# Layer norm statistics of the Mamba layers: from VectorE's batch norm instructions to two accumulating passes on ScalarE

## What was changed

The mean and the variance of the head residual are no longer taken by VectorE (`bn_stats`, `bn_aggr`). ScalarE sums the four tiles at place -16, each with one accumulating activation; GpSimd turns the sums into negated means at place -15; ScalarE sums the squares of the differences at place -6; GpSimd's chain for the standard deviation moves from place -8 to -6. All units, the first two included, now go this way.

```diff
-    STATS_AT, AGGR_AT, GATE_AT = -10, -7, 2
-    SCALARS_AT, DTX_AT = -8, 12
+    STATS_AT, AGGR_AT, GATE_AT = -16, -6, 2
+    SCALARS_AT, DTX_AT = -6, 12
+    MEAN_AT = -15
...
             @block.scalar
             def _(act):
+                def sums(v):
+                    act.wait_ge(rh_loaded, 16 * v + 16)
+                    act.wait_ge(hscal, 4 * v)
+                    for t in range(CT):
+                        ins = nc.scalar.activation(h_out[:, t, :], r_head[:, t, :], ACT.Identity,
+                                                   accum_out=h_sum[:, t:t + 1])
+                    ins.then_inc(hsum_done, 1)
+
+                def squares(v):
+                    act.wait_ge(hsum_done, v + 1)
+                    act.wait_ge(hscal, 4 * v + 1)
+                    for t in range(CT):
+                        ins = nc.scalar.activation(h_out[:, t, :], r_head[:, t, :], ACT.Square,
+                                                   bias=h_nm[:, t:t + 1], accum_out=h_sq[:, t:t + 1])
+                    ins.then_inc(hsq_done, 1)
...
+                        if p == STATS_AT:
+                            sums(v)
+                        if p == AGGR_AT:
+                            squares(v)
...
             @block.vector
-                def statistics(v):
-                    dve.wait_ge(rh_loaded, 16 * v + 16)
-                    for t in range(CT):
-                        ins = v_.bn_stats(hstat[:, t, :], r_head[:, t, :])
-                    ins.then_inc(hst_done, 1)
-
-                def aggregate(v):
-                    own_wait(dve, spare_d, hst_done, v + 1)
-                    own_wait(dve, spare_d, hscal, 4 * v)
-                    for t in range(CT):
-                        ins = v_.bn_aggr(hmv[:, t, :], hstat[:, t, :])
-                    ins.then_inc(hmv_ready, 1)
...
             @block.gpsimd
+                def norm_mean(v):
+                    own_wait(pool, spare_p, hsum_done, v + 1)
+                    own_wait(pool, spare_p, hscal, 4 * v)
+                    ch = Chain(pool, hscal, 4 * v)
+                    ch.step(g_.tensor_scalar(h_nm[:], h_sum[:], -1.0 / D, None, ALU.mult))
+
                 def norm_scalars(v):
-                    own_wait(pool, spare_p, hmv_ready, v + 1)
+                    own_wait(pool, spare_p, hsq_done, v + 1)
                     own_wait(pool, spare_p, xn_done, v)
-                    ch = Chain(pool, hscal, 4 * v)
-                    ch.step(g_.tensor_scalar(h_ve[:], hmv[:, :, 1], EPS, None, ALU.add))
-                    ch.step(g_.tensor_scalar(h_nm[:], hmv[:, :, 0], -1.0, None, ALU.mult))
+                    ch = Chain(pool, hscal, 4 * v + 1)
+                    ch.step(g_.tensor_scalar(h_ve[:], h_sq[:], 1.0 / D, EPS, ALU.mult, ALU.add))
```

More of the change, by code:

```diff
@@ L1039, in emit_attention @@
         r_tail = sb("r_tail", [P, CT, D])
-        hstat = sb("hstat", [P, CT, 6])
-        hmv = sb("hmv", [P, CT, 2])
+        h_sum = sb("h_sum", [P, CT])
+        h_sq = sb("h_sq", [P, CT])
+        h_out = sb("h_out", [P, CT, D])
         h_ve = sb("h_ve", [P, CT])
@@ L1080, in emit_attention @@
         bc_stored = sem("bc_stored")
-        hst_done = sem("hst_done")
-        hmv_ready = sem("hmv_ready")
+        hsum_done = sem("hsum_done")
+        hsq_done = sem("hsq_done")
         hscal = sem("hscal")
@@ L1403, in pieces @@
                         gate(v - 2, q)
[L1404 to L1408, removed]
                 def body(u, par, layer):
@@ L1444, in _ @@
                 v_.memset(one[:], 1.0).then_inc(zero_pads, 1)
[L1445 to L1448, removed]
                 start(pieces)
@@ L1490, in pieces @@
                             make_dtx(v, q)
-                        if p == SCALARS_AT and over(v, 2):
+                        if p == MEAN_AT:
+                            norm_mean(v)
+                        if p == SCALARS_AT:
                             norm_scalars(v)
@@ L1504, in _ @@
                 pool.sem_inc(h_times_c, RC)
-                norm_scalars(0)
-                norm_scalars(1)
                 start(pieces)
```

## What the kernel has to compute

```python
x = x + 0.5 * ffn(layernorm(x))
x = x + attn(layernorm(x))        # the two layers below
x = x + 0.5 * ffn(layernorm(x))

def attn(x, ...):                 # x: (16, 512, 128), float32
    for i in range(2):
        h = layernorm(x, ln_w[i], ln_b[i])     # mean and variance over the 128 features
        h = mamba(h, ...)                      # conv, silu, dt = softplus(...), then for 16 states:
        x = h + x                              #   h_t = exp(dt*A)*h_{t-1} + dt*x*B_t ;  y_t = sum_n h_t*C_t
    return layernorm(x, norm_f_w, norm_f_b)
```

## Baseline

| what | us |
|---|---|
| median of 3 runs (lowest, highest) | 3015.29 (3010.79, 3017.77) |
| the profiled execution, its span | 3013.62, 3011.8 |
| VectorE busy in 1000 to 1400 us | 397.44 |
| GpSimd busy in 1000 to 1400 us | 385.62 |
| TensorE busy in 1000 to 1400 us | 332.90 |
| ScalarE busy in 1000 to 1400 us | 294.85 |
| GpSimd's norm chain of two neighbouring units starts at | 1199.97 and 1252.55 |
| four 128x128 statistics on VectorE (L1384), from the first's start to the last's end | 0.85 |
| four aggregates on VectorE (L1391), likewise | 0.36 |

### Its profile

The page is one execution under the profiler, slowest core; times in us unless marked ns, Lnnn a source line. Parts: engine busy times, 40 slices in busy tenths (PEclk is TensorE's granted clock), DMA queues, the critical chain, the costliest instruction groups (busy, mean ns, idle before and its releaser), DMA issues. The chain is left out here.

```text
span 3011.8 us, 42438 instructions
## 1 busy us (share of the span) xinstructions
PE 2133.2 (71%) x11440; PEld 1512.8 (50%) x11440; DVE 2168.0 (72%) x3886; ACT 1582.3 (53%) x2423; POOL 2291.8 (76%) x1431
## 2 busy tenths in 40 slices
PE   2126999427888888878888888888888522199990
PEld 2124777304555555555555555555555422177770
DVE  6351222347999999999999999999999788412214
ACT  2122333247767677776767777676776234133330
POOL 2573666427999999999999999999999636646661
PEclk9999999758999999999999999989999655599995
DMA  8703444345565556556555655655555322044444
GB/s 310 218 30 97 110 108 115 117 152 164 168 184 174 177 171 181 178 169 181 177 181 172 181 171 161 184 168 174 167 171 179 124 99 88 20 104 111 107 98 173
DMA packets 330644, 452.90 MB, mean 150 GB/s; under 512 B 47584, under 2 KB 171153, under 8 KB 328288
## 3 DMA queue, kind: packets, MB, share of 16 engines
q1 hardware_dynamic: 297120, 420.75, 46.7%
q0 software_dynamic: 30720, 24.63, 3.0%
q10 hardware_dynamic: 2688, 6.29, 0.6%
HBM read 375.18 MB, written 88.83 MB: 154 GB/s over the span
## 5 line engine op out<-in xcount | busy, mean ns | idle before, releaser
L1499 POOL TENSOR_TENSOR Hst<-Hst,Cb 128x1024 f32<-128x1024 f32 x512 | 1197.5, 2364 | 29.6 <-DVE Hst L1428 23.8
L1428 DVE TENSOR_TENSOR_SCAN Hst<-dA,DBX 128x512 f32<-128x512 f32 x768 | 892.2, 1204 | 8.8 <-ACT dA L1359 8.8
L1631 PE MATMUL Y_a<-ident,Hst 128*128 128x128 f32 x4096 | 545.3, 287 | 93.0 <-POOL Hst L1499 92.9
L778 POOL DMA_INDIRECT y_rows<-ye,rows_out x320 | 392.4, 1226 | 259.0 <-DVE ye L752 178.7
L1631 PEld LDWEIGHTS Y_a<-ident,Hst 128*128 128x128 f32 x4096 | 486.4, 148 | 194.2 <-POOL Hst L1499 115.0
L1422 DVE TENSOR_TENSOR DBX<-DTX,Bb 128x512 f32<-128x512 f32 x768 | 488.9, 683 | 43.6 <-ACT DTX L1308 31.0
L1359 ACT ACTIVATE dA<-dt,lt 128x511 f32<-128x511 f32 x768 | 488.9, 710 | 12.0 <-ACT dblT L1273 11.2
L566 POOL DMA_INDIRECT xe_slots<-xn,sidx x256 | 255.8, 999 | 207.4 <-issue 124.4
L723 ACT ACTIVATE hT<-H,b 128x615 f32<-128x615 f32 x256 | 197.9, 773 | 385.8 <-PE H L703 385.7
L1315 ACT ACTIVATE DBX<-dt,lt 128x512 f32<-128x512 f32 x256 | 177.1, 692 | 293.2 <-DVE Hst L1428 293.2
L688 PE MATMUL Y<-w,hT 128*128 128x128 f32 (+1 forms) x2560 | 318.0, 276 | 2.1 <-DVE ye L752 2.1
(11 more groups left out here) (150 smaller groups left out, 2772.7 us busy)
## 6 DMA issues: line engine op xcount, KB each, us to landing
Cb<-bc_rows SPq DMA_DIRECT2D x512, 256.0 KB, 3.7
Bb<-bc_rows SPq DMA_DIRECT2D x384, 256.0 KB, 3.5
w<-in_w SPq DMA_DIRECT2D x128, 256.0 KB, 3.4
Bs<-bc_rows SPq DMA_DIRECT2D x128, 256.0 KB, 5.1
xe_slots<-empty SPq DMA_DIRECT2D x10, 1983.4 KB, 31.7
xe<-xe_slots SPq DMA_DIRECT2D x64, 258.0 KB
yk<-y_rows SPq DMA_DIRECT2D x32, 512.0 KB, 5.2
y_rows<-zeros SPq DMA_DIRECT2D x8, 1024.0 KB, 22.0
```

What stands on the lines that cost most here:

```text
L778: nc.gpsimd.indirect_dma_start(out=y_rows, in_=ye[0:n, q, s, :], in_offset=None, out_offset=bass.IndirectOffsetOnAxis(ap=rows_out[0:n, q, ...
L1428: v_.tensor_tensor_scan(H[:, n % RH, h, :], dA[:, m % RA, h, :], DBX[:, h, :], 0.0, ALU.mult, ALU.add).then_inc(scanned, 1)
L1499: g_.tensor_tensor(H[:, n % RH], H[:, n % RH], Cb[:, s, :].unsqueeze(1).to_broadcast([P, EH, L]), ALU.mult).then_inc(h_times_c, 1)
L1631: ins = mm(Y[:, t, h * P:(h + 1) * P], H[:, n % RH, h, t * P:(t + 1) * P], ident[:], is_transpose=True, start=False, stop=(n == NST - 1 an ...
```

## Expected

VectorE was taken to bound the layers, GpSimd following closely. A 1.6 us wait less 1.03 us saved gives 0.6 us a unit, about 18 us over 32 units: 3032 us, range 2998 to 3066.

## On the chip

Slower: a run takes 0.88% more time than it did.

The kernel after the change took 3042.56 us (3041.05 to 3045.16), the kernel before 3016.53 us on the same chip: ratio 1.0088, 95% interval 1.0069 to 1.0107. It is slower by some 26 us, inside the predicted range and some 11 us above the predicted time.

The account below looks back on a forecast made before the run.

Parts of the forecast that it names:

- VectorE bounds the layers, and loses 1.03 us of work a unit: Layers: VectorE busy 397.44 of 400 us; removing statistics (0.76 us) and aggregates (about 0.27) saves about 33 us over 32 units.
- A pass costs ScalarE 2.2 us: ScalarE, eight added activations a unit: each pass of four estimated at 2.2 us, range 1.6 to 2.8; accumulator's price unknown.
- The first pass leaves ScalarE 0.7 us late behind the powers of state 3: ScalarE, ahead of a unit's first PSUM powers: 2.2 us pass against 1.48 us idle, 0.7 us late, unnoticed by VectorE.
- So VectorE waits 1.6 us for the powers of state 7 in each unit: Before the scan of state 7: 0.7 us lateness plus 1.2 from the second pass, less some 0.3 to spare.
- Nothing was counted for the start, and no wait for the residual's load: First pass: the head residual's load was expected to land just before it starts, so no wait was counted.
- GpSimd's wait for the aggregate goes: GpSimd in the layers: loses its wait of 1.6 us a unit, keeps four small operations, could follow VectorE's gain.
- The sum of the prediction: Whole kernel: 1.6 us wait less 1.03 saved, net 0.6 us a unit, times 32, about 18 us slower.

## Review

### Why the prediction was right in its direction and time, and where it missed

The main cause of the slower time is one that the prediction didn't have: VectorE fetches its instructions again at the loop's jumps. The idle behind these jumps grew by 23.8 us, from 12.6 to 36.4, where the kernel grew by 26; the other terms all but cancel. That the time was met nonetheless is luck, as the sum below shows. With 56 idle increments of an unused semaphore ahead of VectorE's first unit, and nothing else, the changed kernel took 2998.73 us, with no such idle; with 38 of them the kernel before took 3000.04 us; and with 104 the kernel before took 3041.42 us, without the change. So the change as such costs and gains nothing that these runs can tell, and what it cost here comes of where its shorter VectorE program put the loops. The trace counts 318 VectorE instructions an iteration before and 293 after. Instruction packets hold 8 KB (0.88 MB in 108), and within an iteration that fetches, one arrives every 128 or so VectorE instructions; so a loop of 293 or 318 lies across three or four such blocks, depending on where it begins. In the changed kernel's first layer packets start right behind the jump and then at about instructions 22, 157 and 283 of the 293: three block ends within the loop, so four blocks. Begun 56 instructions later, the loop should hold two (an estimate from these counts: near 100 and 230), so three blocks, and there no packet came. In all three shifted kernels it was so: no fetch at the jump where the loop should lie across three blocks, a fetch at each jump where it lay across four, and the numbers of increments were chosen by this. A jump that fetched held VectorE's instructions up for 4.0 to 4.7 us, one that didn't for 0.3 us; part of it is hidden behind scans still running. The instruction packets in the layers were 75 with 36.4 us of stalls and 30 without.

The Trainium skill (Runtime: NRT & Kernel Launch, Instruction fetch mechanics) says that a taken branch whose target isn't in the two pages then held forces a DMA fetch before execution can go on. The trace agrees that such a jump waits for a fetch, 4.0 to 4.7 us here. The page gives blocks of 16 KiB with 256 instructions; VectorE's packets were 8 KB here, and the measurement decides.

Point by point, for what was forecast:

- *VectorE bounds the layers, and loses 1.03 us of work a unit.* Right in kind. An undisturbed unit fell from 52.51 to 51.65 us, so the gain is 0.86 us. Of the other 0.17, some 0.08 us is a short wait for the powers of state 7 that these units still have; the rest isn't settled.
- *A pass costs ScalarE 2.2 us.* Mis-sized: 1.17 us for the sums and 1.54 us for the squares, readouts of the accumulator of 0.19 us each included. The activations with an accumulator lasted 0.29 and 0.39 us, less than the 0.48 us of the normalising ones from which they had been estimated.
- *The first pass leaves ScalarE 0.7 us late behind the powers of state 3.* Wrong: in undisturbed units the pass of 1.17 us uses up the 1.06 us of idle ahead of these powers, but ScalarE still waits 0.3 to 0.42 us for VectorE between their halves, so nothing is carried on.
- *So VectorE waits 1.6 us for the powers of state 7 in each unit.* The place is right, the frequency is not, and the size was met by luck, since it was worked out from passes of 2.2 us. With passes of 2.7 us together in place of 4.4, ScalarE comes just in time (0 to 0.2 us of wait) as long as TensorE's clock is at its full level in the z projection. Where it isn't, the z matmuls take up to 3.5 us in place of 2.0, and the wait is 1.5 to 1.8 us. That was so in 13 of 32 units of the changed kernel and in 7 once the idle behind the jumps was gone; all waits for powers together made 24.1 and 14.3 us. With 56 increments and the second pass moved behind these powers no unit waited there, but no z matmuls were slow there either, so it isn't shown whether the slow clock alone would make the waits. GpSimd then waited 3.3 us a unit for the pass, and the kernel took 3048.74 us.
- *Nothing was counted for the start, and no wait for the residual's load.* Within the layers ScalarE waited for the load only twice, 0.74 and 0.30 us. The first unit's first multiply came 6.9 us later (701.27 in place of 694.34): ahead of it ScalarE now makes the passes itself, and waits 3.42 us for the second unit's residual.
- *GpSimd's wait for the aggregate goes.* It did; it waits for VectorE's scans in its place.

The sum of the prediction was +18 us: a wait of 1.6 us less 1.03, in all units. The trace has +24 at the jumps, +24 for powers (most of it in 13 units), +7 at the start, and about -25 for VectorE's saved work (some 0.86 us a unit), +30 in all for a span that grew by 31.6 us. The forecast had 51 us of waits against 33 us saved. So the time was met by luck: savings and waits were both forecast too high, and the missing term, the jumps, filled the gap. That the rest is even can be seen with the jumps' idle taken out of both kernels by the increments: +14 for powers, +9 at the start, -25 saved.

What stays open: why the granted clock falls in the z stage of some units and not of others. The idle just ahead doesn't decide it, as z matmuls of 3.52 and of 2.00 us stand behind 2.63 and 2.70 us of it. The mean clock is alike before and after (0.886 and 0.883), and yet within the layers the kernel before has no slow z stage and the kernel after 13.

### What to carry to other kernels

Where a kernel has loops whose bodies are a few blocks of instructions long, any change of an engine's instruction count can move its loops onto one block too many. Look for idle time with "issue" as its releaser at the first instruction behind the jump and at the instruction packets, and compare variants only with that idle taken out of both; a few dozen harmless instructions ahead of the loop do it. Work taken off a busy engine and put on one with a quarter of its time idle is only free if no hand-over of that engine's fixed order lies close behind it; measure the slack at the next hand-over, at TensorE's slow clock too.

### What the runs showed of the hardware

- A jump back that had to fetch its target held up VectorE's instructions for 4.0 to 4.7 us, against 0.3 us without a fetch. As idle time of the engine this was 2.4 to 3.0 us, and 3.7 to 5.0 us where the loop began shortly ahead of a block's end (packets at about instructions 9 to 12, 135 and 270 of the iteration); over ten jumps the idle was up to 36.4 us, 1.2% of the time. Semaphore increments that nobody waits for were enough to place the loops.
- An accumulating activation of 128x128 costs ScalarE about 0.29 us (Identity) or 0.39 us (Square with a bias tile), readout included, in a row of four: 1.17 and 1.54 us.
